# A streaming row-gate kernel: blocks of four rows in three buffers, moved as half-partition transfers of 64 KB rows

**Profiler page.** The page is one execution under the profiler, slowest core; times in us unless marked ns, Lnnn a source line. Parts: engine busy times, 40 slices in busy tenths (PEclk is TensorE's granted clock), DMA queues, the critical chain, the costliest instruction groups (busy, mean ns, idle before and its releaser), DMA issues.

```text
span 1245.7 us, 1278 instructions
## 1 busy us (share of the span) xinstructions
DVE 1135.5 (91%) x384; ACT 27.2 (2%) x129; POOL 8.6 (1%) x6
## 2 busy tenths in 40 slices
DVE  5999999999898898988989889898898988989984
ACT  0000000000000000000000000000000000000000
POOL 2000000000000000000000000000000000000000
DMA  9999999999999999999999999999999999999998
GB/s 403 421 437 427 435 434 437 426 436 436 435 428 435 436 431 432 434 437 429 434 434 437 426 437 435 437 426 436 436 432 430 435 436 429 435 432 438 430 435 388
DMA packets 18498, 536.93 MB, mean 431 GB/s; under 512 B 2080, under 2 KB 2112, under 8 KB 2112
## 3 DMA queue, kind: packets, MB, share of 16 engines
q1 hardware_dynamic: 9216, 268.44, 50.0%
q10 hardware_dynamic: 9280, 268.47, 49.9%
HBM read 268.47 MB, written 268.44 MB: 431 GB/s over the span
## 4 chain that ended last, share of the span: by engine, by line
another core or an unknown queue 51%; DMA 20%; DVE 15%; issue 11%; SPq 1%; DVEq 0%; ACTq 0%
DMA out_y<-x 12%; DVE products L90 9%; DMA x<-in_r_X 8%; DVE x L97 6%; SPq L60 1%; DVEq L27 0%; SPq L67 0%; DVEq L88 0%; DVEq L116 0%; ACTq L130 0%
## 5 line engine op out<-in xcount | busy, mean ns | idle before, releaser
L90 DVE SCALAR_TENSOR_TENSOR products<-x,alphas_all 128x4096 f32<-128x4096 f32 x128 | 570.1, 4454 | 93.5 <-DMA x<-in_r_X 91.3
L97 DVE SCALAR_TENSOR_TENSOR x<-x,gain,bias_all 128x4096 f32<-128x4096 f32 x128 | 568.1, 4480 | 0.0
L127 ACT ACTIVATE gain<-dot 128x1 f32<-128x1 f32 x128 | 26.0, 203 | 1191.3 <-DVE products L90 1191.3
L90 DVE DVE_READ_ACCUMULATOR products<-x,alphas_all 128x1 f32 x128 | 18.1, 141 | 0.0
L78 POOL PARTITION_BROADCAST alphas_all<-x x1 | 4.3, 4294 | 7.9 <-DMA x<-in_L_rec_alphas 7.9
L81 POOL PARTITION_BROADCAST bias_all<-x x1 | 4.3, 4297 | 0.0
L127 ACT ACT_TABLE_LOAD x1 | 1.3, 1283 | 2.0 <-issue 2.0
L159 POOL MEMSET const-bfloat16-1.0<- 128x1 bf16 x1 | 0.1, 101 | 0.0
L159 POOL MEMSET const-uint8-127<- 128x1 uint8 x1 | 0.1, 101 | 0.0
L159 POOL MEMSET const-float32-0.0<- 128x1 f32 x1 | 0.1, 98 | 0.2 <-issue 0.2
L159 POOL MEMSET const-float32-1.0<- 128x1 f32 x1 | 0.1, 98 | 0.0
## 6 DMA issues: line engine op xcount, KB each, us to landing
x<-in_r_X SPq DMA_DIRECT2D x64, 4096.0 KB, 28.1
out_y<-x ACTq DMA_DIRECT2D x64, 4096.0 KB, 50.2
x<-in_L_rec_alphas ACTq DMA_DIRECT2D x1, 16.0 KB, 7.5
x<-in_L_rec_bias ACTq DMA_DIRECT2D x1, 16.0 KB, 9.9
```

The source lines that it names most:

```text
L90: nc.vector.scalar_tensor_tensor(products[:], x[s][:, j * D:(j + 1) * D], 1.0, alphas_all[:], ALU.mult, ALU.mult, accum_out=dot[:, k:k + 1 ...
L97: nc.vector.scalar_tensor_tensor(row, row, gain[:, k:k + 1], bias_all[:], ALU.mult, ALU.add).then_inc(scaled, 1)
L127: nc.scalar.activation(gain[:, k:k + 1], dot[:, k:k + 1], ACT.Copy, bias=1.0).then_inc(gain_ready, 1)
```

**Old kernel.**

| what | value |
|---|---|
| median time (3 executions) | 1247.15 us (1247.1 to 1248.13) |
| profiled execution: its time, its span | 1247.54 us, 1245.7 us |
| bytes moved by DMA, mean rate | 536.93 MB, 431 GB/s |
| DMA packets | 18498 |
| VectorE busy | 1135.5 us (91%) |
| ScalarE busy, GpSimd busy | 27.2 us, 8.6 us |
| load, issue to landing (median of 64) | 28.1 us |
| store, issue to landing (median of 64) | 50.2 us |

**Reference program.**

```python
xa = X @ alphas
val = X * xa[:, None]
return val + bias + X        # = X * (1 + xa) + bias
```

**Change tried.** A block is now 128 partitions x 4 rows (8 MB, 64 KB to a partition); 32 blocks go round three buffers. Each block is loaded and stored as two DMAs of 4 MB, one for partitions 0 to 63 and one for 64 to 127, and a half of a buffer is loaded again once the store of that half is complete. The first block is loaded in pairs of rows, and the halves of the first two blocks are issued by SyncE and ScalarE, each on its own queue. The last block is loaded in two pairs of rows over all 128 partitions; the two blocks before it are stored in pairs of rows, the last one row by row, all over 128 partitions. To make room in SBUF, the bias lies in PSUM (GpSimd broadcasts it to a passing place in the third buffer, ScalarE copies it over), and the dot product is taken in two halves of 2048 columns with a small buffer of products; ScalarE joins the two sums with two small activations. The scratch space for DMA descriptors is set to 4096.

```diff
     P = 128
     ROWS, D = X.shape
-    R = 2
+    R = 4
+    H = 2
+    HALF = D // H
+    PAIR = 2
     BLOCKS = ROWS // (P * R)
-    SLOTS = 5
-    ROUNDS = BLOCKS // SLOTS
-    TAIL = BLOCKS - ROUNDS * SLOTS
+    SLOTS = 3
+    LAST = BLOCKS - 1
+    TAIL = SLOTS + BLOCKS % SLOTS
+    ROUNDS = (BLOCKS - TAIL) // SLOTS
...
+    PARTS = [slice(0, P // 2), slice(P // 2, P)]
     x_blocks = X.rearrange("(t p r) d -> t p (r d)", p=P, r=R)
     out_blocks = out.rearrange("(t p r) d -> t p (r d)", p=P, r=R)
...
-        bias_all = sb("bias_all", [P, D])
-        dot = sb("dot", [P, SLOTS * R])
+        products = sb("products", [P, HALF])
+        dot = sb("dot", [P, SLOTS * R * H])
+        half = sb("half", [P, SLOTS * R])
         gain = sb("gain", [P, SLOTS * R])
-        products = ctx.enter_context(nc.psum_tensor("products", [P, D], fp32))
+        bias_all = ctx.enter_context(nc.psum_tensor("bias_all", [P, D], fp32))
         STAGE = SLOTS - 1
-        staged = x[STAGE][0:1, :].rearrange("p (k c d) -> p k c d", c=2, d=PIECE)
+        staged = x[STAGE][0:1, 0:2 * D].rearrange("p (k c d) -> p k c d", c=2, d=PIECE)
+        bias_passing = x[STAGE][:, 2 * D:3 * D]
         alphas_staged = sem("alphas_staged")
         bias_staged = sem("bias_staged")
         alphas_spread = sem("alphas_spread")
         bias_spread = sem("bias_spread")
+        bias_placed = sem("bias_placed")
...
+        x_stored = [[sem(f"x{s}_part{h}_stored") for h in range(2)] for s in range(SLOTS)]
+        ends_stored = sem("ends_stored")
...
+        def loaded_at(s, r):
+            return r * 32 + (0 if s == 0 else 32)
+        def stored_before(s, r):
+            return r * 16 + (16 if s == 0 else 0)
         block = ctx.enter_context(nc.Block())
         @block.sync
         def _(sp):
-            def load(b, s):
-                sp.dma_start(x[s][:], x_blocks[b]).then_inc(x_loaded[s], 16)
-            for s in range(STAGE):
-                load(s, s)
+            def load_part(b, s, h):
+                q = PARTS[h]
+                sp.dma_start(x[s][q, :], x_blocks[b][q, :]).then_inc(x_loaded[s], 16)
+            q = PARTS[0]
+            for i, j in enumerate(range(0, R, PAIR)):
+                sp.dma_start(x[0][q, cols(j, j + PAIR)], x_blocks[0][q, cols(j, j + PAIR)]
+                             ).then_inc(first_loaded[i], 16)
+            load_part(1, 1, 0)
             sp.wait_ge(alphas_spread, 1)
-            sp.wait_ge(bias_spread, 1)
-            load(STAGE, STAGE)
+            sp.wait_ge(bias_placed, 1)
+            for h in range(2):
+                load_part(STAGE, STAGE, h)
             with sp.Fori(1, ROUNDS) as r:
                 for s in range(SLOTS):
-                    sp.wait_ge(x_stored[s], r * 16)
-                    load(r * SLOTS + s, s)
-            for s in range(TAIL):
-                sp.wait_ge(x_stored[s], ROUNDS * 16)
-                load(ROUNDS * SLOTS + s, s)
+                    for h in range(2):
+                        sp.wait_ge(x_stored[s][h], stored_before(s, r))
+                        load_part(r * SLOTS + s, s, h)
+            for b in range(ROUNDS * SLOTS, LAST):
+                s, r = b % SLOTS, b // SLOTS
+                for h in range(2):
+                    sp.wait_ge(x_stored[s][h], stored_before(s, r))
+                    load_part(b, s, h)
+            s, r = LAST % SLOTS, LAST // SLOTS
+            for h in range(2):
+                sp.wait_ge(x_stored[s][h], stored_before(s, r))
+            for i, j in enumerate(range(0, R, PAIR)):
+                sp.dma_start(x[s][:, cols(j, j + PAIR)], x_blocks[LAST][:, cols(j, j + PAIR)]
+                             ).then_inc(last_loaded[i], 16)
...
         @block.vector
         def _(dve):
-            def take_dot(s, j, before):
-                if before is not None:
-                    dve.wait_ge(dot_done, before)
-                k = s * R + j
-                nc.vector.scalar_tensor_tensor(products[:], x[s][:, j * D:(j + 1) * D], 1.0, alphas_all[:],
-                                               ALU.mult, ALU.mult,
-                                               accum_out=dot[:, k:k + 1]).then_inc(dot_done, 1)
-            def scale(s, j):
+            def take_dot(s, j, n, fresh=False):
+                k = (s * R + j) * H
+                for h in range(H):
+                    if not (fresh and h == 0):
+                        dve.wait_ge(dot_done, n * H + h)
+                    nc.vector.scalar_tensor_tensor(products[:], x[s][:, j * D + h * HALF:j * D + (h + 1) * HALF], 1.0,
+                                                   alphas_all[:, h * HALF:(h + 1) * HALF], ALU.mult, ALU.mult,
+                                                   accum_out=dot[:, k + h:k + h + 1]).then_inc(dot_done, 1)
+            def scale(s, j, n):
+                dve.wait_ge(gain_ready, n + 1)
                 k = s * R + j
                 row = x[s][:, j * D:(j + 1) * D]
                 nc.vector.scalar_tensor_tensor(row, row, gain[:, k:k + 1], bias_all[:], ALU.mult, ALU.add
                                                ).then_inc(scaled, 1)
-            def rows(first, s, fresh=False):
-                take_dot(s, 0, None if fresh else first)
-                if fresh:
-                    dve.wait_ge(bias_spread, 1)
-                for j in range(R):
-                    if j < R - 1:
-                        take_dot(s, j + 1, first + j + 1)
-                    dve.wait_ge(gain_ready, first + j + 1)
-                    scale(s, j)
-            dve.wait_ge(x_loaded[0], 16)
+            def rows(n, s, j0=0, j1=R):
+                take_dot(s, j0, n + j0)
+                for j in range(j0, j1):
+                    if j < j1 - 1:
+                        take_dot(s, j + 1, n + j + 1)
+                    scale(s, j, n + j)
             dve.wait_ge(alphas_spread, 1)
-            rows(0, 0, fresh=True)
+            dve.wait_ge(first_loaded[0], 32)
+            take_dot(0, 0, 0, fresh=True)
+            take_dot(0, 1, 1)
+            dve.wait_ge(bias_placed, 1)
+            scale(0, 0, 0)
+            scale(0, 1, 1)
+            dve.wait_ge(first_loaded[1], 32)
+            rows(0, 0, PAIR, R)
             for s in range(1, SLOTS):
-                dve.wait_ge(x_loaded[s], 16)
+                dve.wait_ge(x_loaded[s], 32)
                 rows(s * R, s)
             with dve.Fori(1, ROUNDS) as r:
                 for s in range(SLOTS):
-                    dve.wait_ge(x_loaded[s], r * 16 + 16)
+                    dve.wait_ge(x_loaded[s], loaded_at(s, r))
                     rows(r * (SLOTS * R) + s * R, s)
-            for s in range(TAIL):
-                dve.wait_ge(x_loaded[s], ROUNDS * 16 + 16)
-                rows((ROUNDS * SLOTS + s) * R, s)
+            for b in range(ROUNDS * SLOTS, LAST):
+                s = b % SLOTS
+                dve.wait_ge(x_loaded[s], loaded_at(s, b // SLOTS))
+                rows(b * R, s)
+            for i, j in enumerate(range(0, R, PAIR)):
+                dve.wait_ge(last_loaded[i], 16)
+                rows(LAST * R, LAST % SLOTS, j, j + PAIR)
         @block.scalar
         def _(act):
-            def add_one(k):
-                nc.scalar.activation(gain[:, k:k + 1], dot[:, k:k + 1], ACT.Copy, bias=1.0).then_inc(gain_ready, 1)
-            def store(b, s):
-                act.dma_start(out_blocks[b], x[s][:]).then_inc(x_stored[s], 16)
+            def add_one(k, n):
+                act.wait_ge(dot_done, (n + 1) * H)
+                nc.scalar.activation(half[:, k:k + 1], dot[:, k * H:k * H + 1], ACT.Copy, bias=1.0
+                                     ).then_inc(half_ready, 1)
+                act.wait_ge(half_ready, n + 1)
+                nc.scalar.activation(gain[:, k:k + 1], dot[:, k * H + 1:k * H + 2], ACT.Identity,
+                                     bias=half[:, k:k + 1]).then_inc(gain_ready, 1)
+            def store_parts(b, s, j0=0, j1=R):
+                for h in range(2):
+                    q = PARTS[h]
+                    act.dma_start(out_blocks[b][q, cols(j0, j1)], x[s][q, cols(j0, j1)]).then_inc(x_stored[s][h], 16)
+            def store_rows(b, s, j0, j1):
+                act.dma_start(out_blocks[b][:, cols(j0, j1)], x[s][:, cols(j0, j1)]).then_inc(ends_stored, 16)
+            def whole(b, n, s):
+                for j in range(R):
+                    add_one(s * R + j, n + j)
+                act.wait_ge(scaled, n + R)
+                store_parts(b, s)
+            def pair(b, s, j0, step):
+                for j in range(j0, j0 + PAIR):
+                    add_one(s * R + j, b * R + j)
+                for j in range(j0, j0 + PAIR, step):
+                    act.wait_ge(scaled, b * R + j + step)
+                    store_rows(b, s, j, j + step)
             act.dma_start(staged[:, :, 0, :], alphas_dram).then_inc(alphas_staged, 16)
             act.dma_start(staged[:, :, 1, :], bias_dram).then_inc(bias_staged, 16)
-            def rows(b, first, s):
```

(39 more changed lines are left out.)

8 lines of the change are left out of this document (6 added, 2 removed).

**After the run.** Slower: a run takes 40.7% more time than it did.

| | before | changed |
|---|---|---|
| median time | 1247.4 us (6 executions, 1247.1 to 1248.13) | 1762.01 us (6 executions, 1741.89 to 1800.72) |
| ratio | | 1.4066, 95% interval 1.4021 to 1.4112 |
| span of the profiled execution | 1245.7 us | 1740.1 us |
| DMA bytes, mean rate | 536.93 MB, 431 GB/s | 536.94 MB, 309 GB/s |
| VectorE busy | 1135.5 us | 1145.4 us |

The ratio leaves out executions more than 1.5% above the fastest of their kernel, so it stands a little under the quotient of the medians.

A forecast was written before the change was run, and what follows sets the result against it. The prediction took the DMA transfers to bound the kernel: 1246 us at the mean rate of 431 GB/s, less some 8 us for packets and ends, gave 1238 us, range 1228 to 1300.

The forecast's parts named there:

- that the halves cost nothing while both queues have work: Loads and stores on their queues: the sum from 1246 us to near 1238 us held no term for halving.
- The slower ending: Whole kernel: chance 0.34 of a slower time, with the range ending at 1300 us.
- Larger packets: DMA transfers: at most 17 us to gain from 1246 us; some 8 us counted for packets and ends together.
- VectorE: Split dot: 0.25 us more for each of 128 rows, 32 us in all, fitting in 93.5 us of idle.
- The start and the end: First store still at about 34 us, then stores every 35 us, losing a few us; smaller last store gives about that back.

The follow-up runs named there:

- the two kernels that these loads belong to: Kernel before, every load and store cut in three: partitions 32-95, 0-31, 96-127 took 1521.94 us; partitions 0-63, 64-95, 96-127 took 1591.91 us.

**Why the prediction was wrong.**

**The main cause.** The changed kernel took 1762.01 us where 1238 was forecast, because nearly every load and store is halved: it moves as two transfers, one of partitions 0 to 63 and one of 64 to 127, instead of one over all 128. With all transfers put back to 128 partitions (and with them the issue of all loads to one queue), and all else of the change kept, the kernel took 1287.05 us. With the halving alone added to the kernel before, that kernel went from 1247.35 to 1646.05 us. While only loads run, from 2 to 32 us, halved transfers move 211 GB/s and whole ones 411.

**The step that failed: that the halves cost nothing while both queues have work.** The forecast's sum was 1246 us, the time at the mean rate of before, less 8 us for larger packets and for the ends. It gave the halving no term. So it held only if two halved streams, loads on one queue and stores on the other, together keep up the whole rate. No row of the profile showed that. Between 400 and 1100 us packets of both directions were under way in over 99.9% of the time, and they moved 317 GB/s together where the kernel before moved 433.

**The slower ending: its reach was wider than the range.** A chance of 0.34 for a slower kernel went with a range that ended at 1300 us. That end was the author's estimate, some 60 us for half the rate while one direction runs alone, a tenth of the time; no row bears the term out, and no run shows it. It was short in itself: a tenth of 1246 us at half the rate adds some 125 us. What the runs showed in its place is half the rate for halved loads alone, 211 GB/s against 411 from 2 to 32 us, and a loss that did not wait for one direction to run alone: 317 GB/s against the 433 of before between 400 and 1100 us with both under way, a mean rate of 309 GB/s over the whole span, and some 515 us more in all.

**Larger packets.** They were to bring a part of 8 us. Between 400 and 1100 us, with 64 KB packets in both directions, one DMA engine of the changed kernel with whole transfers moved 26.3 GB/s of loads and 27.1 of stores, against 27.0 of each with the 32 KB packets of the kernel before. With loads nearly alone, from 2 to 32 us, it was 26.6 (12.68 MB in 99.2% of 16 engines x 30 us, about two thirds of it still in the 32 KB packets of the first block) and 26.5. So the packets brought nothing that these rates show. That the best slices before showed 437 GB/s and the mean was 431 was read as overhead that longer packets would remove; no run bears that out, and with whole transfers the changed kernel was still 40 us slower than the kernel before.

**VectorE.** Its added work was forecast as 32 us inside its idle time. The dots and the reading of the sums went from 588.2 us to 606.9, busy time as a whole from 1135.5 to 1145.4. That step held, with the size too high; VectorE did not set the end.

**The start and the end.** The first store was to leave at about 34 us, as before. It left at 51.45 us in the changed kernel, because the halved first loads took 33.3 us to land. Part of that is the split issue: with the halving alone in the kernel before, one queue for all loads, the first block landed at 24.18 us. With whole transfers in the changed kernel the first store left at 34.68 us, and the later ones some 36 us apart (52.68, 88.55, 124.42 us), as forecast. The estimates of a few us each way, for this spacing of the stores and for the smaller last store, are too small to be read against the loss.

**What to carry to other kernels.**

When the transfers bound the kernel, cut a tile along its columns or rows in the free dimension, not across partitions. Loads of partitions 0 to 63 and 64 to 127 took twice the time for their bytes while loads ran alone here (211 GB/s from 2 to 32 us in the kernel before with every transfer halved, against 411); in the changed kernel with whole transfers a first block loaded as two pairs of rows, each over all 128 partitions, lost nothing (424 GB/s in the same window, against 411 in the kernel before, whose loads are not cut). Do not count on the other queue to fill the missing half: with loads and stores both halved and both under way all the time, the rate was 317 GB/s instead of 433. In a profile, read the GB/s row beside the DMA busy row, and divide a queue's bytes by its share of the engines' time; that number shows slow packets where the busy digits show only nines.

**What the runs showed of the hardware that was not expected.**

- Two queues that each carry one half do not make a whole. In the changed kernel SyncE loaded partitions 0 to 63 and ScalarE partitions 64 to 127 of the first blocks, on separate queues. From 2 to 32 us one DMA engine moved 13.4 GB/s (7.24 MB in 112.7% of 16 engines x 30 us), against 13.0 where one queue loaded both halves in turn, and 26.5 where whole transfers did.
- A transfer of 64 partitions need not be slow. While loads ran alone, one of partitions 32 to 95 ran at 23.8 GB/s for one engine and one of partitions 0 to 63, with the same bytes, at 13.3. With loads and stores both under way, from 400 to 1100 us, the two kernels that these loads belong to ran at one rate, 352 GB/s, against 433 with uncut transfers; why the difference is gone there is open.
- Loads into one side of SBUF suffer more than stores from it: the changed kernel took 1775.13 us with halved loads and whole stores, 1595.67 us with whole loads and halved stores (one execution each), both against 1287.05 us with neither halved. Between 400 and 1100 us the halved load packets ran at 15.4 GB/s for one engine in the first of these kernels, the halved store packets at 18.9 in the second. With both halved, the load packets bear nearly all (16.5, against 24.9 for the store packets). The cause of this difference was not tried.
- A load can hold up the stores behind it. The rate of the changed kernel climbs from 209 GB/s in the first fortieth of the span to over 300 from the fifth on. ScalarE's 4 MB load of half of the second block, issued at 3.50 us on the queue of the stores, took 98.5 us to land, and the first stores, issued behind it at 51.45 us, took 77.0 us. In its first 102 us that queue moved 8.42 MB: ScalarE's loads (two times 4.19 MB), the two vectors, and nothing of the stores. So the first 100 us moved loads almost alone, at the rate of halved loads (216 GB/s from 43.5 to 100 us), and the rate rose when the stores joined: 284 from 100 to 180 us, 315 from 180 to 400. With the halving alone in the kernel before, where the stores have their queue to themselves, it was 312 already from 50 to 100 us. What this order of the queue cost was not tried by itself.
